# Who adds the parts of the retention's levels: one VectorE instruction for four chunks in place of one instruction each on VectorE and GpSimd

### What does this kernel compute?

```python
k = k / jnp.maximum(jnp.linalg.norm(k, axis=-1, keepdims=True), 1e-12)
gamma = jax.nn.sigmoid(Wg * k + bg)
lam = jax.nn.sigmoid(Wl * k + bl)
rho = (1.0 - lam) * gamma
...
def step(S, inp):
    q_t, k_t, v_t, r_t = inp
    rho_col = r_t[:, :, None, :]
    outer = v_t[:, :, :, None] * k_t[:, :, None, :]
    S = rho_col * S + (1.0 - rho_col) * outer
    y_t = jnp.einsum('bhv,bhvk->bhk', q_t, S)
    return (S, y_t)
_, ys = jax.lax.scan(step, S0, (qs, ks_, vs, rs))
out = ys.transpose(1, 0, 2, 3).reshape(Bn, Tn, Dn)
return out @ Wo.T
```

### What was edited?

VectorE adds all four chunks of a level in one instruction. GpSimd keeps only the masks, so that its mask for a level no longer stands behind an addition in its program. The semaphore that counted GpSimd's additions goes, and ScalarE's first high parts now wait for VectorE's addition, as the last two did.

```diff
--- before.py
+++ after.py
@@ -2037,7 +2037,6 @@
     HEADS = 2
     CH = NC // HEADS
     NL = len(LEVELS)
-    HALF = NC // 2
     with ExitStack() as ctx:
         def sb(name, shape, dt=F32):
             return ctx.enter_context(nc.sbuf_tensor(f"rn_{name}", shape, dt))
@@ -2058,11 +2057,11 @@
 
         (w_used, z_hi, z_lo, y_hi, y_lo, proj_ps, k_done, qv_done, sq_done, ss_ps, knorm_done, kmax_done,
          kinv_done, kn_done, gam_done, lam_done, nrho_done, u_done, pref_done, a_ps, a_done, am_done, ut_ps, ut_done,
-         y_ps, part_done, yT_done, half_done, u_step, psec_done, p_step, out_ps, x_done,
+         y_ps, part_done, yT_done, u_step, psec_done, p_step, out_ps, x_done,
          next_z) = semaphores(core, "rn", """
          w_used zT_hi zT_lo yT_hi yT_lo proj_ps k_done qv_done sq_done ss_ps knorm_done kmax_done
          kinv_done kn_done gam_done lam_done nrho_done u_done pref_done a_ps a_done am_done ut_ps ut_done
-         y_ps part_done yT_done half_done u_step psec_done p_step out_ps x_done next_z""")
+         y_ps part_done yT_done u_step psec_done p_step out_ps x_done next_z""")
         stream.freed = [(w_used, n + 1) for n in range(head.HEAD, 4 * NC)]
         next_norm = NextNorm(core, "rn")
 
@@ -2223,7 +2222,7 @@
                     act.activation(ut[:, k % 2, t, :], core.bank[UT[t % 2]][:, :], ACT.Copy).then_inc(ut_done, 1)
                 copy_p(k + 1)
             for c in range(NC):
-                act.wait_ge(*((half_done, NL - 1) if c < HALF else (yT_done, NL - 1)))
+                act.wait_ge(yT_done, NL - 1)
                 act.activation(zT_hi[:, c, :], yT[:, c, :], ACT.Copy).then_inc(y_hi, 1)
             for t in range(NT):
                 next_norm.scalar(act, t)
@@ -2250,13 +2249,8 @@
                 pool.tensor_tensor(dst, src, mask, ALU.mult).then_inc(am_done, 1)
             masked(0)
             masked(1)
-            for i in range(1, NL):
-                if i < NL - 1:
-                    masked(i + 1)
-                pool.wait_ge(part_done, NC * i + HALF)
-                if i >= 2:
-                    pool.wait_ge(half_done, i - 1)
-                add_part(pool, slice(0, HALF), LEVELS[i]).then_inc(half_done, 1)
+            for i in range(2, NL):
+                masked(i)
 
         @block.vector
         def _(dve):
@@ -2320,11 +2314,10 @@
                     dve.wait_ge(y_ps, NC * i + c + 1)
                     if i >= 2:
                         dve.wait_ge(yT_done, i - 1)
-                        dve.wait_ge(half_done, i - 1)
                     dve.tensor_tensor(part[:, c, :], core.bank[LEVEL[c]][:, 0:TOK // 2], psec[:, i % 2, c, :],
                                       ALU.mult).then_inc(part_done, 1)
                 dve.wait_ge(part_done, NC * (i + 1))
-                add_part(dve, slice(HALF, NC), m).then_inc(yT_done, 1)
+                add_part(dve, slice(0, NC), m).then_inc(yT_done, 1)
 
             next_u_and_p(1)
             for c in range(NC):
```

### Where does the old version spend its time?

The page is one execution under the profiler, slowest core; times in us unless marked ns, Lnnn a source line. Parts: engine busy times, 40 slices in busy tenths (PEclk is TensorE's granted clock), DMA queues, the critical chain, the costliest instruction groups (busy, mean ns, idle before and its releaser), DMA issues. The chain is left out here.

```text
span 1114.9 us, 18313 instructions
## 1 busy us (share of the span) xinstructions
PE 1084.7 (97%) x7382; PEld 834.0 (75%) x7382; DVE 539.9 (48%) x1143; ACT 466.8 (42%) x893; POOL 246.3 (22%) x238
## 2 busy tenths in 40 slices
PE   7999999999999999999999999999999999899988
PEld 6657777777777777778977888767657776678867
DVE  5112323222224554354547322676726788648875
ACT  4433333345554333351111322276426677536421
POOL 0003434100000000050452575096002000074300
PEclk9999999999999999999999999999999999999989
DMA  8125565623332433260822231564356653350031
GB/s 317 48 97 212 187 227 202 217 101 129 132 135 69 133 116 114 86 236 13 298 80 76 76 101 42 208 217 151 132 226 227 218 210 115 143 180 1 1 151 39
DMA packets 62741, 157.90 MB, mean 142 GB/s; under 512 B 5824, under 2 KB 15424, under 8 KB 57024
## 3 DMA queue, kind: packets, MB, share of 16 engines
q1 hardware_dynamic: 51424, 127.09, 32.7%
q10 hardware_dynamic: 11232, 29.63, 7.3%
HBM read 109.51 MB, written 47.19 MB: 141 GB/s over the span
## 5 line engine op out<-in xcount | busy, mean ns | idle before, releaser
L234 PE MATMUL bank<-ahead_ctx_hi,ahead_w_hi 128*128 128x512 f32 x384 | 158.0, 411 | 8.0 <-DVE ahead_w_lo L869 7.2
L234 PE MATMUL bank<-ahead_ctx_hi,ahead_w_lo 128*128 128x512 f32 x384 | 151.1, 393 | 0.0
L234 PE MATMUL bank<-ahead_ctx_lo,ahead_w_hi 128*128 128x512 f32 x384 | 150.8, 393 | 0.0
L915 DVE COPY xa_q_all<-bank 128x128 f32<-128x128 f32 x32 | 9.3, 291 | 206.5 <-PE bank L707 206.5
L234 PE MATMUL bank<-xa_wv_hi,ahead_ctx_hi 128*128 128x512 f32 x256 | 99.8, 390 | 0.0
L234 PE MATMUL bank<-xa_wv_lo,ahead_ctx_hi 128*128 128x512 f32 x256 | 99.6, 389 | 0.0
L234 PE MATMUL bank<-xa_wv_hi,ahead_ctx_lo 128*128 128x512 f32 x256 | 99.6, 389 | 0.0
L486 ACT ACTIVATE xa_v<-bank 128x512 f32<-128x512 f32 x64 | 38.2, 598 | 133.2 <-PE bank L234 133.1
L234 PEld LDWEIGHTS bank<-ahead_ctx_hi,ahead_w_hi 128*128 128x128 f32 x384 | 72.9, 190 | 26.2 <-DVE ahead_ctx_lo L463 7.2
L234 PEld LDWEIGHTS bank<-ahead_ctx_hi,ahead_w_lo 128*128 128x128 f32 x384 | 72.6, 189 | 15.8
L234 PEld LDWEIGHTS bank<-ahead_ctx_lo,ahead_w_hi 128*128 128x128 f32 x384 | 73.0, 190 | 14.0 <-issue 0.2
(11 more groups left out here) (310 smaller groups left out, 2324.7 us busy)
## 6 DMA issues: line engine op xcount, KB each, us to landing
ahead_staging<-in_ff_w SPq DMA_DIRECT2D x32, 512.0 KB, 4.6
ahead_kv_d<-ahead_staging ACTq DMA_DIRECT2D x64, 256.0 KB, 2.4
xa_kv<-ahead_kv_d SPq DMA_DIRECT2D x16, 1024.0 KB, 6.8
xa_ctx_raw<-in_ctxT SPq DMA_DIRECT2D x32, 256.0 KB, 3.4
tiles_d<-ahead_staging SPq DMA_DIRECT2D x16, 512.0 KB, 3.9
ahead_ctx_d<-ahead_ctx_hi SPq DMA_DIRECT2D x6, 1024.0 KB, 4.9
ahead_ctx_d<-ahead_ctx_lo SPq DMA_DIRECT2D x6, 1024.0 KB, 7.0
ahead_ctx_hi<-ahead_ctx_d ACTq DMA_DIRECT2D x6, 1024.0 KB, 6.0
```

What stands on the lines that cost most here:

```text
L234: last = pe.matmul(out, lhsT[i], rhs[j], start=start and n == 0, stop=stop and n == 2)
L915: dve.tensor_copy(q_all[:, 2 * g:2 * g + 2, S * b:S * b + S], core.bank[BO][:, 0:2 * S].rearrange("p (c s) -> p c s", c=2)).then_inc(o_don ...
```

### How fast was the old version?

| what | us |
|---|---|
| median of 3 runs | 1115.92 |
| lowest and highest of them | 1115.36, 1116.55 |
| the profiled execution: time, span | 1116.7, 1114.9 |
| TensorE busy | 1084.7 (97%) |
| VectorE busy | 539.9 (48%) |
| ScalarE busy | 466.8 (42%) |
| GpSimd busy | 246.3 (22%) |
| GpSimd additions into `yT`, 6 times, median of one | 1.275 |
| VectorE additions into `yT`, 6 times, lowest, median, highest of one | 0.691, 1.209, 1.226 |
| VectorE products into `part`, 24 times, median of one | 0.416 |
| first product of the levels, first product with the output weights (start in the span) | 1018.30, 1056.53 |

### What happened to the run time?

Run time stayed within half a per cent, up by 0.26%.

The kernel with the change takes 1118.79 us (median of 13 runs, 1117.45 to 1122.34) against 1115.92 us (13 runs, 1115.04 to 1118.29). The ratio is 1.0026, 95% interval 1.0019 to 1.0033: slower by 2.9 us, from 2.1 to 3.7. The profiled execution of after has a span of 1117.1 us against 1114.9.

A forecast was written before the change was run, and what follows sets the result against it. TensorE was taken to pace the levels at an unchanged 5.80 us, with a serial chain after the last level. Adding its 1.2 us delay to 1115.92 gave 1117.1 us, range 1116.0 to 1118.6.

The forecast's parts named there:

- The delay: After the last level: one full addition of about 1.23 us plus one high part of 0.6 start TensorE some 1.2 us later.
- The forecast's own two times for the low part: After the last level: chunk 0's low part starts at 1055.87 us before the change, at about 1057.0 after it.
- TensorE's pace in the levels: In the levels: TensorE sets the pace, its products staying 5.80 us apart, so the levels end when they do now.
- VectorE's update of `u`: In the levels: without GpSimd masking beside it, falls from 2.17 towards 1.23 us, about 0.9 us a level.
- the 1.23 us given as its bound: In the levels: the addition of all four chunks is bounded by the 1.23 us row for 1024 elements.
- the sum: Whole kernel: 1115.92 + 1.2 = 1117.1 us, with only the delay after the last level added.
- the clock term: After TensorE's idle gap: a longer gap may prolong the lowered clock or swallow some of it, minus 0.6 to plus 1 us.
- The way to a slower time that had been named: Lowered clock prolonged by the gap, and additions colliding with masks so VectorE delays TensorE in a few levels: about 1118.6 us.

### Why was the prediction wrong, and in what it was right?

- **The main cause of the slower time is the last level's addition.** Made whole on VectorE, it ends later and holds back ScalarE's first high part, on which the low part and TensorE's first product with the output weights depend. That product came 10.42 us after the start of the last two levels' products instead of 9.10, so 1.32 us later, in every trace with a whole last addition (10.41 to 10.42), and 9.10 in every trace without. With the last level alone made whole the kernel took 1117.86 us beside 1115.7, ratio 1.0015; with that addition alone put back to two halves the change fell from 1.0026 to 1.0006. Over the four pairs of kernels that differ in nothing else the last level costs 1.7 us (1.0 to 2.4), out of 2.9.
- **The delay had been forecast, as 1.2 us,** from an addition of 1.23 us and one high part behind it in series. That mechanism was right: the addition took 1.23 us, and the delay was 1.32. The forecast's own two times for the low part, 1055.87 and 1057.0, give 1.13, which it rounded up to 1.2.
- **TensorE's pace in the levels had been forecast to stay, and it did.** The products start 5.80 us apart before and after. VectorE's update of `u` fell from 2.17 to 1.23 us, also as forecast, and bought nothing: with it VectorE waits 0.36 to 0.42 us a level for ScalarE, which it had not done in most levels before. The whole addition beside a mask took 1.51 to 1.59 us, somewhat more than the 1.23 us given as its bound, which moved no product of TensorE either.
- **The step that failed is the sum: 1115.92 + 1.2 puts the whole additions of levels 1 to 5 at nothing, and centres the clock term on zero.** Of the 2.9 us measured 1.3 are the delay; 1.6 were missing. In four pairs of kernels that differ in nothing else, those with the five additions whole are slower by ratios of 0.0006, 0.0011, 0.0011 and 0.0006, 0.95 us in the mean (0.2 to 1.7). The time does not lie in the levels, which take 29.13 us from first to last in both forms. About 0.4 us of it stands at the very end: the last store of the output is complete 2.4 us after its issue in place of 2.0, in each of the four traces with these additions whole, and in each of them a packet of instructions is loaded beside the end of that store, which in the other four was loaded more than 2 us before its issue. That this load holds the store back fits all eight traces, but was not tried by moving it alone. The profile of the kernel before could not tell where it would fall. For the rest, some 0.5 us and within the uncertainty, no place was found; in the pair with the last level halved and the gap filled a granted clock lower by 0.0010 in the mean of the runs can account for nearly all of the difference, so part of the rest may be the clock's.
- **The clock was forecast as a term from -0.6 to +1 us, and it leans to plus.** The profile of the change shows the lower level granted for 6.7 us over the output products where the kernel before has 3.5, and that section took 1.13 us longer. But a kernel with the same gap of 3.17 us had 3.5 us, and in the next stage the change had 3.2 us against 6.8, and the time from its first VectorE mix to its last addition was 1.33 us shorter; so a single profile does not price it. The timed runs do it better. With the gap filled by unread transposes the clock stayed at 1.00 over the output products, and the last level then cost 1.4 us (mean of 0.0015 and 0.0010), close to the serial 1.32; with the gap open it cost 2.0 us. The difference, 0.6 us, is what the longer gap may cost by the clock, the next stage included; it is smaller than its uncertainty, so the clock's share of the loss is not shown.
- Put together, 1.3 us of delay, about 0.6 for the clock and about 0.95 for levels 1 to 5 make the 2.9 us measured; the last two come from the same runs as that total, so their fit is no further evidence. Forecast were 1117.1 us and at most 1118.6; it was 1118.79. The way to a slower time that had been named, VectorE delaying TensorE in a few levels, did not occur: the additions still overlap the masks by some 0.5 us, but TensorE's products keep their 5.80 us.

### What carries over to other kernels?

An addition split over two engines may be worth nothing in a steady loop that another engine paces, and yet be worth all its time in the last turn of the loop, where its result is what everything waits for: look at the last turn separately. Here half of the last addition on the second engine let the next step start 1.3 us sooner; finishing first the one chunk that the next step needs might do more, but was not tried. If a serial delay is put beside an idle gap of TensorE, fill the gap in both versions to separate the delay from the clock, and compare the clock over all timed runs and not that of one profile. Here unread transposes were worth 2.1 us to the kernel before by themselves. An effect of 0.1% is better measured by several pairs of kernels that differ in one thing than by one pair of profiles, whose parts moved by up to 1.3 us from one to the other.

### What did the runs show of the hardware that had not been expected?

- A gap of TensorE of 1.84 or 1.85 us is followed by a granted clock of 0.50 for 3.5 us; with 14 transposes in it, which leave 0.31 us, the clock stays at 1.00 over the output products. The kernel before drops from 1115.7 to 1114.02 us by that.
- After the gap of 3.16 us the clock was low for 6.7 us in one profile, and after one of 3.17 us for 3.5 us in another. In the next stage, with nearly the same gaps each time, it was low for 3.2 us in three of the eight profiles, all with a whole last addition, and for 6.8 us in the five others, one of them with a whole last addition. Whether the later start makes the shorter stretch more likely is open.
- GpSimd's masks of levels 4 to 16 took 1.74 to 1.59 us beside VectorE's update of `u`, and that of level 32 1.55 us beside the end of an addition; moved over VectorE's products out of PSUM and the start of its addition the four took 1.30 to 1.10 us.
- The last store of the output was complete 2.0 us after its issue in four kernels, and 2.38 to 2.40 us in four others. In those one of its 16 parts is late, and a packet of 8 KB of instructions (0.31 us) was loaded just ahead of that part's report; in the first four the packet was loaded more than 2 us before the issue. A change in how five earlier additions are done thus went with 0.4 us at the end of the kernel.
